# A four-layer graph network on one core: how the attention layer spreads its source scores, in which order its engines take their work, and how many gathered tiles it keeps

### Which function is being tuned?

```python
def _L2_gnn_ref(node_features, edge_index, W, a):
    src, tgt = (edge_index[0], edge_index[1])
    h = node_features @ W
    s_src = h @ a[:d_out]
    s_tgt = h @ a[d_out:]
    e = leaky_relu(s_src[src] + s_tgt[tgt], negative_slope=0.2)
    m = segment_max(e, tgt, num_segments=N)
    e_exp = exp(e - m[tgt])
    denom = segment_sum(e_exp, tgt, num_segments=N)
    attention = e_exp / denom[tgt]
    h_prime = segment_sum(h[src] * attention[:, None], tgt, num_segments=N)
    return elu(h_prime)
...
x = _layernorm(x + _L0_gnn_ref(...)); x = _layernorm(x + _L1_gnn_ref(...))
x = _layernorm(x + _L2_gnn_ref(x, edge_index, L2_gnn_W, L2_gnn_a)); x = _layernorm(x + _L3_gnn_ref(...))
```

### Which lines change?

The source scores of a group are copied by ScalarE as 8 single columns instead of 8 diagonal matrices, and TensorE spreads each by one product of 128 columns (the column repeated 128 times as the weights, the identity as the moving side). s_tgt is no longer added by TensorE: VectorE makes the mask of the next group ahead of time and adds s_tgt to it, and the masked score is then one sum of the mask and PSUM. ScalarE takes the columns of group g+1 before the copy of group g-1, and TensorE takes the scores of group g+1 before the sums of group g-1. The ring holds 20 groups of 8 tiles, so GpSimd may run 7 groups ahead instead of 3. Its places are worked out modulo 160 by a few more VectorE operations on one row, and a second table of places serves the last layer.

```diff
+L2_RING = 20
+LT2 = T8 // (G * L2_RING)
 AHEAD = LONG - (W + G - 2) // G
+L2_AHEAD = L2_RING - (W + G - 2) // G
...
-        l2_ring = tab_flat[:, 0:LONG * G * D2]
-        l2_rows = [l2_ring[:, k * G * D2:(k + 1) * G * D2].rearrange("p (u f) -> p u f", f=D2) for k in range(LONG)]
-        l2_dst = [aux_flat[:, k * G * P:(k + 1) * G * P].rearrange("p (u e) -> p u e", u=G) for k in range(RING)]
+        l2_ring = tab_flat[:, 0:L2_RING * G * D2]
+        l2_rows = [l2_ring[:, k * G * D2:(k + 1) * G * D2].rearrange("p (u f) -> p u f", f=D2) for k in range(L2_RING)]
+        l2_dst = [aux_flat[:, k * G * P:(k + 1) * G * P].rearrange("p (u e) -> p u e", u=G) for k in range(2)] + [buf_b[:, k, :, :] for k in range(2)]
+        l2_places = aux_flat[0:1, 2 * G * P:2 * G * P + S // G * GP].bitcast(I32)
         dst_turned = aux_flat[:, 0:S]
...
 
             def l2_tiles(i, k):
-                pool.wait_ge(index_in[k % RING], i * (16 * LONG // RING) + (16 * (k // RING) + 16))
+                pool.wait_ge(index_in[k % RING], i * (16 * L2_RING // RING) + (16 * (k // RING) + 16))
                 pool.sem_inc(s.passed, 1)
-                tile_gathers(att_tab, l2_rows, i * LONG + k, k, s.l2_sums)
+                tile_gathers(att_tab, l2_rows, i * L2_RING + k, k, s.l2_sums)
...
                               dst_rows[bass.ds(g * G, G), :].rearrange("u e -> (u e)").partition_broadcast(P)).then_inc(dst_in[q], 16)
 
-            def l2_diagonals(g, q):
+            def l2_columns(g, q):
                 at, needed = load_rows(g)
                 act.wait_ge(s.l2_landed, needed)
                 act.wait_ge(s.l2_scored, g + 1)
                 for u in range(G):
-                    last = act.activation(l2_diag[q % 2][:, u, :], ident[:, :], ACT.Copy, scale=l2_ring[:, bass.ds(at[u] + D1, 1)])
-                last.then_inc(s.l2_diagonals, 1)
+                    last = act.activation(s_cols[:, q % 2, u:u + 1], l2_ring[:, bass.ds(at[u] + D1, 1)], ACT.Copy)
+                last.then_inc(s.l2_columns, 1)
 
             def l2_exps(g, q):
                 act.wait_ge(s.l2_maxima, g + 1)
...
                 act.wait_ge(s.l2_turned, g + 3)
-                act.wait_ge(s.l2_sums, g + (AHEAD - 1))
+                act.wait_ge(s.l2_sums, g + (L2_AHEAD - 1))
                 act.activation(l2_hot[q % 2], regions(2, P), ACT.Copy).then_inc(s.l2_hots, 1)
...
             def l2_act(g, q, age):
-                if 1 <= age:
-                    l2_hots(g - 1, (q - 1) % RING)
                 if age + 3 < 2 * ITER:
                     act.wait_ge(s.l2_masked, g + 1)
                     l2_load_dst(g + 3, (q + 3) % RING)
                 if age + 1 < 2 * ITER:
-                    l2_diagonals(g + 1, (q + 1) % RING)
+                    l2_columns(g + 1, (q + 1) % RING)
+                if 1 <= age:
+                    l2_hots(g - 1, (q - 1) % RING)
                 l2_exps(g, q)
 
...
             def l2_scores(g, q):
-                pe.wait_ge(s.l2_diagonals, g + 1)
+                pe.wait_ge(s.l2_columns, g + 1)
                 pe.wait_ge(s.l2_masked, g + 1)
-                for h in range(2):
-                    pe.matmul(ps[:, h, :], ones[:, :], l2_diag[q % 2][:, 4 * h:4 * h + 4, :].rearrange("p u e -> p (u e)"), start=True, stop=False)
-                    last = pe.matmul(ps[:, h, :].rearrange("p (u e) -> p u e", e=P), ident[:, :],
-                                     bc(t_step[:, bass.ds(g * G + 4 * h, 4)].unsqueeze(2), [P, 4, P]), start=False, stop=True)
+                for u in range(G):
+                    last = pe.matmul(region(u, P), bc(s_cols[:, q % 2, u:u + 1], [P, P]), ident[:, :], start=True, stop=True)
                 last.then_inc(s.l2_scored, 1)
...
-                rel, at, _ = load_steps(g, P, D2)
+                rel, at, _ = load_steps(g, l2_places, P, D2, L2_RING)
...
+                if age + 1 < 2 * ITER:
+                    l2_scores(g + 1, (q + 1) % RING)
                 if 1 <= age:
                     l2_sums(g - 1, (q - 1) % RING)
-                if age + 1 < 2 * ITER:
-                    l2_scores(g + 1, (q + 1) % RING)
                 l2_turns(g, q)
 
...
+            link(dve.tensor_scalar(turn_row, row_s[:, 0:S], 1639.0, None, ALU.mult))
+            link(dve.tensor_scalar(turn_row, turn_row, 18, None, ALU.arith_shift_right))
+            link(dve.scalar_tensor_tensor(turn_row, turn_row, -float(L2_RING * G), row_s[:, 0:S], ALU.mult, ALU.add))
...
-            KL2 = 6
+            KL2 = 5
+
+            def l2_masks(g, q, turn):
+                mask = l2_dst[q]
+                dve.wait_ge(dst_in[q], turn * 16 + 16)
+                dve.tensor_scalar(mask, mask, ids[:, 0:1], -MASK, ALU.not_equal, ALU.mult).then_inc(s.l2_edges_masked, 1)
+                dve.wait_ge(s.l2_edges_masked, g * 2 + 1)
+                dve.tensor_tensor(mask, mask, bc(step_slice(t_step, g).unsqueeze(2), [P, G, P]), ALU.add).then_inc(s.l2_edges_masked, 1)
 
             def l2_maxima(i, q):
                 g = i * RING + q
                 b = q % 2
-                mask, score = l2_dst[q], l2_score[b]
+                score = l2_score[b]
                 k = 0
 
...
                 dve.wait_ge(s.l2_scored, g + 3)
                 dve.wait_ge(s.l2_exps, g + 1)
-                dve.scalar_tensor_tensor(score, mask, MASK, ps[:, 0:2, :].rearrange("p c (u e) -> p (c u) e", e=P),
-                                         ALU.subtract, ALU.add).then_inc(s.l2_masked, 1)
+                dve.tensor_tensor(score, l2_dst[q], regions(0, P), ALU.add).then_inc(s.l2_masked, 1)
                 dve.wait_ge(s.l2_masked, g + 2)
                 chain(dve.scalar_tensor_tensor(score, score, 0.2, score, ALU.mult, ALU.max))
...
 
+            def l2_dve(i, q, age):
+                l2_maxima(i, q)
+                if age + 1 < 2 * ITER:
+                    l2_masks(i * RING + (q + 1), (q + 1) % RING, i + (q + 1) // RING)
+                if 2 <= age:
+                    l2_adds(i * RING + (q - 2), (q - 2) % RING)
+
+            l2_masks(0, 0, 0)
             for q in range(RING):
-                l2_maxima(0, q)
-                if 2 <= q:
-                    l2_adds(q - 2, q - 2)
-            with dve.Fori(1, TURNS) as i:
+                l2_dve(0, q, q)
+            with dve.Fori(1, TURNS - 1) as i:
                 for q in range(RING):
-                    l2_maxima(i, q)
-                    l2_adds(i * RING + (q - 2), (q - 2) % RING)
+                    l2_dve(i, q, RING)
+            for q in range(RING):
+                l2_dve(TURNS - 1, q, 2 * ITER - RING + q)
             for q in range(2):
                 l2_adds(2 * ITER - 2 + q, 2 + q)
             dve.wait_ge(s.l2_added, 4 * ITER + 4)
...
```

More of the change, by code:

```diff
@@ L50 @@
 LREST = T8 // G - LT * LONG
+L2_RING = 20
+LT2 = T8 // (G * L2_RING)
+LREST2 = T8 // G - LT2 * L2_RING
 AHEAD = LONG - (W + G - 2) // G
+L2_AHEAD = L2_RING - (W + G - 2) // G
 WPC = 7
@@ L65 @@
 EPS = 1e-5
-assert 0 < AHEAD and LREST == RING and PLACES_AT + S // G * GP + 2 * P <= 2 * W * D and WPP * PAIRS == W and LONG * G == P and TURNS * RING * G == S and SPAD == S + RING * G and SB == TB and CHUNKS * WPC == W and PAIRS * WPP == W and CHUNKS % 2 == 0 and ITER % 2 == 0 and ITER * PAIR == S and CH <= 512 and SROWS * D1 // P % ZEROS == 0
+assert 0 < AHEAD and LREST == RING and L2_RING % RING == 0 and all((t * 1639) >> 18 == t // (L2_RING * G) for t in range(T8)) and L2_RING * G * D2 + S <= 2 * W * D and 2 * G * P + S // G * GP <= W * D1 and PLACES_AT + S // G * GP + 2 * P <= 2 * W * D and WPP * PAIRS == W and LONG * G == P and TURNS * RING * G == S and SPAD == S + RING * G and SB == TB and CHUNKS * WPC == W and PAIRS * WPP == W and CHUNKS % 2 == 0 and ITER % 2 == 0 and ITER * PAIR == S and CH <= 512 and SROWS * D1 // P % ZEROS == 0
 def build(nc, x, src, dst, ea16, ea64, w_edge, b_edge, w_node, b_node,
@@ L153, in build @@
         gate_i = gate_s[:, :].bitcast(I32)
-        l2_ring = tab_flat[:, 0:LONG * G * D2]
-        l2_rows = [l2_ring[:, k * G * D2:(k + 1) * G * D2].rearrange("p (u f) -> p u f", f=D2) for k in range(LONG)]
-        l2_dst = [aux_flat[:, k * G * P:(k + 1) * G * P].rearrange("p (u e) -> p u e", u=G) for k in range(RING)]
+        l2_ring = tab_flat[:, 0:L2_RING * G * D2]
+        l2_rows = [l2_ring[:, k * G * D2:(k + 1) * G * D2].rearrange("p (u f) -> p u f", f=D2) for k in range(L2_RING)]
+        l2_dst = [aux_flat[:, k * G * P:(k + 1) * G * P].rearrange("p (u e) -> p u e", u=G) for k in range(2)] + [buf_b[:, k, :, :] for k in range(2)]
+        l2_places = aux_flat[0:1, 2 * G * P:2 * G * P + S // G * GP].bitcast(I32)
         dst_turned = aux_flat[:, 0:S]
-        win_row = aux_flat[0:1, RING * G * P:RING * G * P + S]
-        next_win = aux_flat[:, RING * G * P:RING * G * P + S]
+        win_row = buf_a[:, :, :, :].rearrange("p a b c -> p (a b c)")[0:1, 0:S]
+        next_win = tab_flat[:, L2_RING * G * D2:L2_RING * G * D2 + S]
+        turn_row = next_win[0:1, :].bitcast(I32)
```

(56 more changed lines are left out.)

### What does the profiler show before the change?

How to read it: one execution, slowest core, us unless ns; L and a number is a source line. 1 busy time by engine, 2 the same in 40 slices (tenths; PEclk the granted TensorE clock), 3 DMA queues, 4 the chain that set the end, 5 groups by cost and what they waited for, 6 DMA issues and landing times.

```text
span 15265.8 us, 177885 instructions
## 1 busy us (share of the span) xinstructions
PE 8809.9 (58%) x45006; PEld 7496.4 (49%) x45007; DVE 6418.5 (42%) x12992; ACT 3051.8 (20%) x6542; POOL 8849.5 (58%) x8046
## 2 busy tenths in 40 slices
PE   5788777755555555578857777774333334333334
PEld 5787777744444444467734444442333333333333
DVE  6444444444444444489844444444212213212213
ACT  0111111101111111166634444442000000000000
POOL 3888888864555555500036666652666664666664
PEclk7666666657777777799967777776555555555555
DMA  5333333333333333333222222221111111111111
GB/s 89 18 18 18 18 18 18 18 48 92 91 92 92 91 91 92 90 101 98 89 48 64 61 64 63 63 61 31 23 23 23 23 23 26 23 23 23 23 23 22
DMA packets 851083, 769.33 MB, mean 50 GB/s; under 512 B 652785, under 2 KB 660805, under 8 KB 848966
## 3 DMA queue, kind: packets, MB, share of 16 engines
q0 software_dynamic: 446272, 333.87, 16.6%
q1 hardware_dynamic: 371597, 322.68, 6.7%
q10 hardware_dynamic: 33170, 112.27, 2.2%
HBM read 569.49 MB, written 197.82 MB: 50 GB/s over the span
## 4 chain that ended last, share of the span: by engine, by line
issue 25%; PE 16%; another core or an unknown queue 14%; SPq 10%; POOL 9%; DMA 9%; DVE 8%; DVEq 4%; ACT 3%; ACTq 3%; POOLq 0%
POOL lane_tab L661 8%; DMA lane_tab<-rows,idx 8%; SPq L556 7%; PE ps L1123 3%; PE ps L1207 3%; PE ps L1138 2%; PE ps L1208 2%; ACTq L435 2%; ACT buf_b L859 2%; SPq L418 2%; DVE buf_c L1515 1%; DVE acc_w L1749 1%; DVEq L441 1%; PE ps L1162 1%
## 5 line engine op out<-in xcount | busy, mean ns | idle before, releaser
L685 POOL DMA_INDIRECT tab<-gcn_tab,idx x3136 | 2983.8, 951 | 1835.1 <-issue 1257.5
L661 POOL DMA_INDIRECT lane_tab<-rows,idx x1664 | 2599.3, 1562 | 617.4 <-issue 614.6
L685 POOL DMA_INDIRECT tab<-att_tab,idx x1568 | 1577.5, 1006 | 2251.6 <-DVEq L1651 1326.8
L1138 PE MATMUL ps<-tab,buf_d 128*128 x3328 | 788.9, 387 | 2123.6 <-issue 2076.1
L1138 PEld LDWEIGHTS ps<-tab,buf_d 128*128 128x128 f32 x3328 | 783.2, 320 | 2263.2 <-issue 2263.0
L1749 DVE TENSOR_TENSOR acc_w<-acc_w,ps 128x512 f32 x416 | 284.7, 684 | 3444.6 <-remote 2810.8
L675 POOL DMA_INDIRECT buf_b<-src_tab,idx x832 | 834.7, 1003 | 803.8 <-issue 399.5
L675 POOL DMA_INDIRECT acc_w<-src_tab,idx x832 | 841.7, 1012 | 659.1 <-DVEq L1518 404.1
L1097 PE MATMUL ps<-tab,buf_d 128*128 x3328 | 886.5, 359 | 374.0 <-DVEq L1519 330.2
L1037 PE MATMUL ps<-ident,srcg 128*128 128x128 f32 x3328 | 726.6, 406 | 628.0 <-DVE srcg L1402 625.2
L1138 PE MATMUL ps<-tab,buf_a 128*128 x3328 | 762.9, 424 | 531.7 <-issue 415.4
(11 more groups left out here) (276 smaller groups left out, 17623.2 us busy)
## 6 DMA issues: line engine op xcount, KB each, us to landing
y_stash<-buf_c SPq DMA_DIRECT2D x208, 512.0 KB
tab<-y_stash SPq DMA_DIRECT2D x208, 512.0 KB, 3.3
aux<-dst_rows ACTq DMA_DIRECT2D x208, 512.0 KB
aux<-in_edge_attr_dram SPq DMA_DIRECT2D x1696, 32.0 KB
tab<-gcn_tab,idx POOLq DMA_INDIRECT x3136
lane_tab<-rows,idx POOLq DMA_INDIRECT x1664
tab<-att_tab,idx POOLq DMA_INDIRECT x1568
buf_b<-src_tab,idx POOLq DMA_INDIRECT x832
```

Of the source, the lines that this page charges most:

```text
L661: pool.indirect_dma_start(lane_tab[k][:, :], bass.IndirectOffsetOnAxis(ap=idx[:, b, u:u + 1], axis=0), rows[:, b, u, 0:D1], None, compute_ ...
L685: pool.indirect_dma_start(to[k][:, u, :], None, table[:, :], bass.IndirectOffsetOnAxis(ap=idx[:, k % RING, u:u + 1], axis=0)).then_inc(row ...
L1138: last = pe.matmul(ps_flat[:, bass.ds(rel[u] + q * 512, D)], g_hot[q][:, u, :], g_ring[:, bass.ds(at[u], D)], start=False, stop=True, skip ...
```

### What were the times without the change?

| what | value |
|---|---|
| median of 3 runs | 15298.25 us (15251.3 to 15321.76) |
| the profiled execution | 15267.63 us, span 15265.8 us |
| busy share of the span | PE 58%, DVE 42%, ACT 20%, POOL 58% |
| mean granted TensorE clock | 0.657 of full speed |
| scores of the attention, first product to last (L1207) | 7807.7 to 10443.0 us |
| clock granted from 9000 to 9500 us | 0.77 |
| chain of waits, 9000 to 9040 us | PE L1207 26.5%, PE L1208 24.9%, issue 22.8%, PE L1228 15.9%, PE L1216 6.6%, ACT L873 5.2% |

### What did the forecast say?

A loop through TensorE and ScalarE bounds the attention (2,635 us), then GpSimd: 208 x 10.3 = 2,140 us, about 495 us less, some 10 us given back; 15298 - 485 = 14813 us. Predicted 14820 us, 14690 to 15010 us in 8 of 10 cases.

### What happened to the run time?

Run time went down by 1.6%.

The changed kernel takes 15037.94 us (median of 4 runs, 15005.17 to 15087.12) against 15301.9 us before: ratio 0.9835, 95% interval 0.9807 to 0.9863. It is 1.65% faster: 264 us of the 485 us that were forecast for the whole kernel.

The account below looks back on a forecast made before the run.

Parts of the forecast that it names:

- What bounds the kernel before: Attention: no engine full; a loop of TensorE's turned weights, ScalarE's copy and diagonals, and score products sets 12.66 us per group.
- What is removed: Attention, per group: score products fall from 6.3 us, freeing 2.7 to 4.5 us; small ScalarE copies save 1 to 1.5 us.
- What is added: Attention: a VectorE sum of 1.22 us, its round from 7.1 to about 8.4 us; one-row operations cost some 10 us.
- GpSimd as an even supply: Attention's next limit: 10.0 us per group of tiles, at least 1,965 us for 196; 10.1 to 10.6 us per group of steps.
- The other side: Attention: lower TensorE clock, new VectorE waits, 12.7 us per group, about 15310 us; within 0.5% 0.04, slower by over 0.5% 0.02.

### Why half of the forecast gain came

**The main cause.** What bounds the attention now is GpSimd's stream of gathers together with what happens to TensorE under it, and not the engines' own work. That work did shrink to 7.8 us per group: when GpSimd made 4 gathers per group instead of 8, the groups behind the first 20 took 7.87 us on the mean and the kernel 14571 us (15466 us before on that chip), with TensorE's and VectorE's work whole. With all 8 gathers the attention took 2366 us, 11.4 us per group. Rounds of 7.8 us alternate with hold-ups of 10 to 95 us in which TensorE's finished work is reported late; they add 749 us over the median, against 104 us in the kernel before. From 9000 to 10000 us ScalarE stood idle 486 us before the copy that waits for TensorE's turned weights and 57 us before the columns that wait for gathered rows. Not all of the 749 us is the price of late reports: 1567 gathers at 1.25 us are 1959 us, 350 us more than 207 rounds of 7.8 us, and this much the forecast had in it. The 207 intervals between the groups are 4.85 us shorter at the median, which is 1005 us; 645 us more of hold-ups are given back, and what the short intervals differ by makes the rest to the 266 us that the attention won.

**What bounds the kernel before: right.** The loop through ScalarE's copy and diagonals and TensorE's products was said to set the 12.66 us. Behind the last gather of the kernel before its groups still took 10.5 to 13.1 us, so no gather set them; with the loop gone they take 7.8 us.

**What is removed: right.** Score products were to fall from 6.3 us to between 1.8 and 3.6 us; they take 2.7 us. Eight columns take ScalarE 0.95 us where eight diagonals took 2.45 us, a saving of 1.5 us (forecast 1 to 1.5 us).

**What is added: right in price.** The new sum takes 1.23 us (forecast 1.22 us), VectorE's round 7.7 to 7.8 us (forecast 8.4 us), and the one-row operations cost about 4 us instead of 10 us (2 us ahead of the attention and 2 us behind it).

**The step that failed: GpSimd as an even supply at 1.25 us per gather, seldom held up, and 10.1 to 10.6 us per group of steps from it.** The forecast took the engines' paces one by one and let the slowest set the group. Measured are 2366 / 207 = 11.4 us. Told from GpSimd's side, its 2360 us from first to last gather are 1567 starts at 1.25 us (1959 us), 280 us of gathers that came slower, and 121 us of stops at the ring's limit. Beyond the bare gathers the forecast had 175 us for all losses (2,140 us against 1,965 us), without naming either part; they took about 400 us. Neither part is the cause by itself:

- The slow gathers are those beside VectorE's operations on two operands in SBUF: those that start under the new sum take 1.74 us on the mean and those under the slope 1.50 us, those under a reduction or the sum that reads PSUM 0.95 us. The Trainium skill, "SBUF — State Buffer", section "Who interferes with whom", says that a VectorE instruction with two SBUF inputs contends with a GpSimd instruction that reads SBUF, and that one with at most one SBUF input, outside the 2-port modes, does not. The trace agrees for the two sums, the slope and the reduction. But when the sum was replaced by a reduction of the same length, the gathers fell from 1.10 to 0.98 us and the kernel won nothing (0.992 of the kernel before, beside 0.986 for the changed kernel on the same chip). What GpSimd won it spent standing at its limit, behind TensorE.
- Nor do fewer stops at the limit win anything. With a lead of 3 groups instead of 7 the attention took 2568 us (in its first half some of the waits were then for tiles). With a pause after every 8 gathers no interval was over 16.4 us, but GpSimd's own pace, pauses and all, then set 2506 us. The changed kernel itself took 2366 us on one chip and 2471 us on another, where the kernel with the reduction took 2540 us. Across all kernels with 8 gathers a group took 11.4 to 12.4 us.

**What is shown of the cause and what is open.** Shown: the hold-ups end with 4 gathers per group, and not with half of the score products left out (833 us of hold-ups). They are mostly no lack of tiles: in 24 of the 33 long intervals, and in 68 of 71 when the changed kernel was taken again, the ring held at least two groups more than the next two need. And the reports are late: in the two traces of the changed kernel 53 of 530 and 86 of 526 reports of TensorE's scores, sums and turned weights came over 10 us behind the end of their record, and none of 436 in the kernel before. In the kernel with 4 gathers there were 10 of 504, all while it still made 8 gathers per group, in its first 20 groups of tiles. Argued only: that a break in the stream of gathers lets the reports through. With a pause after each 8 gathers 164 of 211 pauses held a report of finished sums, but rounds and pauses kept one beat there; and a pause after every 16 gathers, added to the kernel with the reduction, left its attention as it was (2548 and 2540 us). Open: by what path the gathers reach TensorE. Issuing and landing rows were halved together, and no run parted them; the total DMA traffic is not it, as it was higher with 4 gathers (84 GB/s against 70 GB/s). Every run here was traced, so a part of the tracing itself in the late reports is not excluded either. Also open is why the free rounds run between hold-ups at all while gathers go on.

**The other side: did not come.** The way to a slower kernel was that TensorE, with less work, gets the lower clock throughout and a group takes 12.7 us again. From 9000 to 10000 us the granted clock was 0.70 to 0.73 of 2.4 GHz (0.77 before): less, but not the lower level of 1.2 GHz throughout, and the free rounds kept their 7.8 us.

### What carries over to other kernels?

When a tight loop is loosened, the next limit need not be the slowest engine's own pace: measure the stage once with the background stream (here the gathers) halved, which tells in one run whether the engines or their company set the time. Read intervals as a distribution and not as a mean; a median of 7.8 us under a mean of 11.4 us says that something stops the stage and not that its parts are slow. And a change of the waits that only moves a stop elsewhere wins nothing: a shorter lead, pauses, and faster gathers all left 12.1 to 12.4 us per group here. Last, take a trace of the unchanged kernel beside each experiment: two traces of the changed kernel differed by 105 us in the attention and had 33 and 71 long intervals.

### What did the runs show of the hardware that was not expected?

- TensorE's records ended 11 us before their report (9019.28 and 9030.22 us), while 1.25 us gathers ran unbroken; afterwards the reports of three stages came within 0.25 us of each other (9023.05, 9023.14 and 9023.30 us with the reduction).
- A gather takes 1.74 us instead of 0.95 us beside a VectorE sum of two SBUF operands, and 1.03 us when it overlaps the 0.75 us mask operation on one operand alone.
- Gathers that got faster (1.10 to 0.98 us) won nothing: all seven runs with the reduction (15268.97 us or more) were slower than all four of the changed kernel beside it (15265.69 us or less).
